# Zero products between the first transposes of LayerNorm 1, and the constants moved behind the first normalised pair

**Profile.** The page is one execution under the profiler, slowest core; times in us unless marked ns, Lnnn a source line. Parts: engine busy times, 40 slices in busy tenths (PEclk is TensorE's granted clock), DMA queues, the critical chain, the costliest instruction groups (busy, mean ns, idle before and its releaser), DMA issues.

```text
span 296.3 us, 4826 instructions; the slowest of 8 cores (291.9 to 296.3 us)
## 1 busy us (share of the span) xinstructions
PE 283.2 (96%) x1774; PEld 254.3 (86%) x1774; DVE 181.7 (61%) x434; ACT 142.1 (48%) x320; POOL 85.8 (29%) x90
## 2 busy tenths in 40 slices
PE   6699999999999998979999999999999999999996
PEld 2498888998899887969889999889998899889895
DVE  2839968724754765787645677557684676423443
ACT  2355446530664344676546557424574254604441
POOL 1538000330004203657244732104646122000000
PEclk9668999999999999988999999999999999999999
DMA  6980000038200002212112310001274002200001
GB/s 156 323 293 8 3 0 0 3 93 337 86 0 2 0 18 68 77 37 72 39 35 72 111 69 0 2 0 38 71 281 147 0 1 63 81 2 0 0 2 35
DMA packets 8390, 19.45 MB, mean 66 GB/s; under 512 B 1072, under 2 KB 1840, under 8 KB 7984
## 3 DMA queue, kind: packets, MB, share of 16 engines
q1 hardware_dynamic: 8080, 19.01, 19.8%
q10 hardware_dynamic: 288, 0.14, 0.3%
HBM read 16.53 MB, written 2.36 MB: 64 GB/s over the span
## 4 chain that ended last, share of the span: by engine, by line
PE 84%; DVE 6%; issue 5%; ACT 2%; DMA 2%; POOLq 0%; POOL 0%; ACTq 0%; DVEq 0%
PE bank L52 24%; PE bank L53 23%; PE bank L54 23%; PE bank L1031 5%; DMA mats<-in_c_mats 2%; PE bank L410 1%; PE bank L1088 1%; PE bank L518 1%; PE bank L1192 1%; DVE p_t L1529 1%; PE bank L1077 1%; PE bank L1043 1%; DVE y L335 1%; PE bank L348 1%; DVE prob L1517 0%
## 5 line engine op out<-in xcount | busy, mean ns | idle before, releaser
L953 POOL TENSOR_TENSOR w_split<-w_raw,w_split 128x512 fp32r<-128x512 f32 x26 | 33.4, 1289 | 36.0 <-ACT w_split L1320 36.0
L959 POOL TENSOR_SCALAR prob<-prob,inv_sum 128x128 f32<-128x128 f32 (+7 forms) x32 | 24.1, 752 | 62.3 <-DVE inv_sum L1627 62.3
L1346 ACT ACTIVATE prob<-prob,minus_max 128x128 f32<-128x128 f32 (+7 forms) x32 | 24.8, 775 | 28.0 <-DVE minus_max L1517 28.0
L52 PE MATMUL bank<-keys,q_abs 128*128 128x512 f32 (+2 forms) x88 | 32.4, 368 | 0.9 <-DVE q_abs L1491 0.9
L54 PE MATMUL bank<-keys,q_abs 128*128 128x512 f32 (+2 forms) x88 | 30.8, 350 | 0.0
L1529 DVE TENSOR_TENSOR p_t<-bank,p_t 128x384 fp32r<-128x384 f32 (+3 forms) x48 | 24.0, 530 | 11.0 <-ACT p_t L1361 10.8
L53 PE MATMUL bank<-keys,q_abs 128*128 128x512 f32 (+2 forms) x88 | 30.7, 349 | 0.0
L52 PE MATMUL bank<-p_t,value 128*128 128x512 f32 (+2 forms) x80 | 29.7, 371 | 0.4 <-DVE p_t L1529 0.4
L1513 DVE TENSOR_SCALAR bank<-bank 128x512 f32<-128x512 f32 (+3 forms) x48 | 26.9, 560 | 3.9 <-PE bank L54 2.7
L54 PE MATMUL bank<-p_t,value 128*128 128x512 f32 (+2 forms) x80 | 28.9, 361 | 0.0
L53 PE MATMUL bank<-p_t,value 128*128 128x512 f32 (+2 forms) x80 | 28.8, 360 | 0.0
(11 more groups left out here) (186 smaller groups left out, 739.0 us busy)
## 6 DMA issues: line engine op xcount, KB each, us to landing
w_raw<-in_wo SPq DMA_DIRECT2D x8, 256.0 KB, 2.8
w_dn_spill<-q_abs SPq DMA_DIRECT2D x1, 2048.0 KB, 11.0
q_abs<-w_dn_spill SPq DMA_DIRECT2D x1, 2048.0 KB, 8.7
raw_ug<-in_ug SPq DMA_DIRECT2D x3, 512.0 KB, 10.5
w_raw<-in_wv SPq DMA_DIRECT2D x6, 256.0 KB, 2.8
w_raw<-in_wq SPq DMA_DIRECT2D x6, 256.0 KB, 2.6
w_raw<-in_wk SPq DMA_DIRECT2D x6, 256.0 KB, 2.7
raw_dn<-in_dn SPq DMA_DIRECT2D x1, 1024.0 KB, 14.0
```

Source lines behind the costliest of these rows:

```text
L52: nc.tensor.matmul(out, lhs[HI], rhs[HI], start=start, stop=False, **kw)
L953: nc.gpsimd.tensor_tensor(split(*a, LO), w_raw[:, n % RAW, :], split(*a, HI).bitcast(F32), ALU.subtract).then_inc(w_lo, 1)
L959: nc.gpsimd.tensor_scalar(row, row, inv_sum[:, u % KT:u % KT + 1], 1.0, ALU.mult, ALU.mult)\
L1346: nc.scalar.activation(row, row, ACT.Exp, scale=-1.0, bias=minus_max[:, g:g + 1], accum_out=row_sum[:, g:g + 1]).then_inc(exp_done, 1)
```

**Timings so far.**

- median time, 3 runs: 297.81 us
- profiled execution: its time: 298.15 us
- profiled execution: span of the slowest core (core 5): 296.3 us
- spans of cores 0 to 7: 295.1, 291.9, 293.1, 294.8, 293.1, 296.3, 293.9, 292.3 us
- TensorE busy, core 5: 283.2 us, 96%
- VectorE, ScalarE, GpSimd busy, core 5: 181.7, 142.1, 85.8 us
- granted clock in 10 to 12 us, cores 0 to 7: 0.50, 1.00, 1.00, 0.50, 0.58, 0.50, 0.50, 1.00
- granted clock in 14 to 16 us, cores 0 to 7: 0.50, 1.00, 1.00, 0.50, 0.50, 0.50, 0.50, 0.50
- constants on VectorE, core 1 (four operations of 0.16 to 0.23 us): 5.16 to 5.67 us
- constants on VectorE, core 5: vectors at 4.94 us, matrices 7.23 to 7.60 us

**Computes.**

```python
def ffn(x):                       # SU_* are signs, Wscale_* are scales
    x = fwht(x * SU_ug) / 64      # normalised Walsh-Hadamard over 256
    up, gate = x @ W_up.T * Wscale_up * 64, x @ W_gate.T * Wscale_gate * 64
    x = fwht(silu(gate) * up * SU_dp) / 64
    return x @ W_down.T * (Wscale_dp * 64)

x = x + 0.5 * ffn(layernorm(x))           # x: 2 x 1024 x 256, float32
x = x + attention(layernorm(x))           # 16 heads of 128, causal, ALiBi, clip
x = x + 0.5 * ffn(layernorm(x))
```

**Change tried.** TensorE's first warm-up is four products in place of three. After the first transposes, and again after the first sign products, four zero products of 128 columns are added. All of them go to bank 1, which the second sign products are the first to use. On VectorE the step `consts` comes after `ln1_apply` 0 in place of before it.

```diff
-WARM_UP = 3
 PE_STEPS = [
-    ("warm_up",), ("ln1_turn", 0), ("had1", 0), ("ln1_turn", 1), ("had1", 1), ("up_gate", 0, 0), ("up_gate", 0, 1),
+    ("warm_up", 4, 512), ("ln1_turn", 0), ("warm_up", 4, 128), ("had1", 0), ("warm_up", 4, 128), ("ln1_turn", 1),
+    ("had1", 1), ("up_gate", 0, 0), ("up_gate", 0, 1),
...
 DVE_STEPS = [
-    ("zeros",), ("ln1_stats", 0), ("consts",), ("ln1_apply", 0), ("ln1_stats", 1), ("ln1_turn", 0), ("ln1_apply", 1),
+    ("zeros",), ("ln1_stats", 0), ("ln1_apply", 0), ("consts",), ("ln1_stats", 1), ("ln1_turn", 0), ("ln1_apply", 1),
...
-            def warm_up():
+            def warm_up(products, cols):
 
                 pe.wait_ge(zeros_set, 1)
                 zeros = own_x[:, :, :].rearrange("p t d -> p (t d)")
-                for _ in range(WARM_UP):
-                    nc.tensor.matmul(bank[0], zeros[:, 0:P], zeros, start=True, stop=True)
+                for _ in range(products):
+                    nc.tensor.matmul(bank[1][:, 0:cols], zeros[:, 0:P], zeros[:, 0:cols], start=True, stop=True)
...
                 if kind == "warm_up":
-                    warm_up()
+                    warm_up(*a)
```

**Forecast.** The slowest of eight cores sets the time: core 5, slowed by its clock drop, gives back nearly 4.4 us, less 0.5 and up to 1 us, leaving 3: 297.8 - 3 = 294.8 us, put at 295.1 for a possible drop; range 293.3 to 298.0.

**Effect.** New time over old: 0.9923, so faster.

| | before | after |
|---|---|---|
| median time (6 runs each, same chip) | 297.79 us (297.43 to 298.70) | 295.81 us (294.67 to 296.24) |
| ratio | | 0.9923, 95% interval 0.9906 to 0.994 |
| profiled execution: time, slowest span | 298.15 us, 296.3 us | 294.67 us, 292.9 us |
| spans, fastest to slowest core | 291.9 to 296.3 us | 291.5 to 292.9 us |
| start of the first 512-column up/gate product, by core | 16.35 to 20.50 us | 16.21 to 17.13 us |

The kernel is 1.98 us faster, 0.8%. The profiled execution after the change was the fastest of its six, so its own distance (298.15 to 294.67) is larger than that of the medians.

A forecast was written before the change was run, and what follows sets the result against it.

The forecast's parts named there:

- the clock is what the change acts on: At the start, TensorE on some cores drops to 0.5 (1.2 GHz), core 5 until about 19.6 us; the change reaches both gaps.
- the first pair would come earlier: Before the first transposes: with the constants behind the first normalised pair, y no longer waits for the matrices; core 5 waited 1.79 us.
- The fourth long product: In TensorE's first warm-up: adds at most 1.72 us and ends by 8.31 us, before the transposes of 8.39 us.
- Each group of short products: Before sign products and second transposes: four 128-column products cost 1.72 us at 1.2 GHz, 0.86 us at 2.4 GHz.
- That they would fit: The short products fit gaps of 1.11 us before the sign products and 0.98 us before the second transposes.
- The price of the moved constants: On VectorE: constants now follow the first pair and delay the second statistics and the chain behind by about 0.5 us.
- Core 5 was charged up to 1 us for starting later than core 1: At the start: core 5 pays up to 1 us of its gain because it still starts later than core 1.
- the two terms: Charges against core 5's gain: 0.5 us for the constants and up to 1 us for starting later than core 1.
- the gain itself: Whole kernel: core 5 gives back nearly 296.3 - 291.9 = 4.4 us; after the charges 3 us are left.
- one core that drops at the start: One of eight cores may still lose the clock, as core 7 did late; forecast set at 295.1 instead of 294.8 us.
- The strongest way to the other side: At the start: one core loses the clock anyway, short products cost 2.2 us, about 299.5 us; chance of slower 0.12.

The follow-up runs named there:

- the second trace of the changed kernel: Profile of the whole change run once more, unaltered, on a second chip, against the kernel before (297.89 us there): 295.87 us, ratio 0.9933.
- the other two kernels that ran on their chip: Whole change without the short products, 296.89 us, and the moved constants alone, 297.13 us; kernel before on that chip 297.85 us.
- the one of 326.22 us: One execution of the kernel before, nothing changed, in which cores of one die ran for long at a lower granted clock; 326.22 us.
- the one of 303.91 us: One execution of the changed kernel in which cores of one die ran for long at a lower granted clock; 303.91 us.

**Why the prediction was nearly right, and which step was off.**

The main cause: four short zero products in each of two gaps keep TensorE's granted clock at 1.00 (2.4 GHz) through the start. Two kernels on one chip that differ in them alone, both with three long products and the moved constants, took 294.61 us with them, with all eight cores at 1.00 up to 20 us, and 297.13 us without, when all eight fell to 0.50 (1.2 GHz). With the rest of the change in place and only the short products left out, the kernel took 296.89 us, five of eight cores fell to 0.50, and the slowest core began its first 512-column product at 19.2 us. With them, and the moved constants left out, it took 294.24 us on the same chip, and the last core began that product at 17.7 us.

- That the clock is what the change acts on was right. Before it, six of eight cores were granted 0.50 between 14 and 16 us; after it none was up to 20 us, in both traces of the changed kernel. The Trainium skill, in "TensorE: Matmul & The Clock Gate", Part 1, tells of two states of TensorE's clock, 1.2 GHz after idling and 2.4 GHz after sustained work. The trace agrees in the levels (0.50 and 1.00) and in the order: on the slowest core before the change 0.50 came after a wait of 1.79 us, and after the change, with no wait there above 0.87 us, it did not come. But like waits did not act alike: before the change two cores kept 1.00 through 1.11 us ahead of the first sign products and 0.93 to 0.98 us ahead of the second transposes, and a third lost it soon after the same two.
- That the first pair would come earlier was right, but it is worth little by itself: with the moved constants alone the kernel took 297.13 us against 297.85 us, and every core lost its clock in the stretch that follows, with waits such as 1.35 and 1.15 us on core 2. Its use seems to be as insurance. With the short products alone, and the wait ahead of the transposes as before, it took 296.96 us where the whole change took 295.87 us on the same chip; the times alone don't separate these two, but two cores fell, after waits of 1.92 and 1.94 us, while one with 1.71 us did not. That kernel lacks the fourth long product too, so which of the two shortened the wait enough is not told apart there.
- The fourth long product was taken to add up to 1.72 us and to end by 8.31 us. It cost less: the four ended at 6.67 to 7.75 us over the cores, and on core 5 all four took 5.99 us where three had taken 5.15 us. The change does without it as long as the constants are moved (294.61 us with three long products).
- Each group of short products was put at 0.86 us at 2.4 GHz and 1.72 us at 1.2 GHz. The groups took 1.05 to 1.06 us at 1.00, and 1.41 and 1.46 us on a core that had fallen. That they would fit was right: core 1 began its first sign products 1.72 us after its transposes with them and 1.74 us without.
- The price of the moved constants was put at 0.5 us on a core that had kept its clock. It was 0.42 us: core 1 began its first 512-column product at 16.77 us in place of 16.35 us. Its span grew by 0.3 us.
- Core 5 was charged up to 1 us for starting later than core 1. It paid 0.14 us (16.91 against 16.77 us), because its first pair no longer waited for the matrices: its transposes began at 7.27 us, those of core 1 at 7.32 us. With the constants, the two terms were 0.9 us too high for core 5, whose gain was put at 2.9 us and came out at 3.4 us. They made the forecast gain smaller, and so by luck hid a part of the miss that comes next.
- The term that was mis-sized is the gain itself. The prediction took 3 us, from the difference between the slowest core of one profile (296.3 us) and its best core (291.9 us). The two profiles bear it out for that core, 3.4 us, but the medians moved by 1.98 us, and the prediction of 295.1 us, which had allowed 0.3 us for one core that drops at the start, was 0.7 us too low. What was left out is a second loss of clock, far behind the start. Near 128 to 136 us TensorE waits up to 0.6 us and then 1.2 to 1.3 us for VectorE (ahead of lines 1008 and 1031). Every core has these waits in every trace, and on some the clock goes to 0.50 for 3 to 4 us. In each of the eight traces of this study between one and four cores did so, 22 of 64 in all, and the slowest core was always one of them. In the second trace of the changed kernel core 0 fell there and took 293.5 us, while cores 1 to 3 beside it took 291.7 to 292.4 us. With the start even on all cores this has a large part in who is last, and it stays. In five of the six executions behind the median the slowest core took 293.5 to 294.4 us at a mean clock of 0.984, the same as this core 0; for these executions there is no trace, so that it was the same stretch is read from the clock alone.
- Left out with it was a second handicap. The slowest cores of those five executions are all among cores 0 to 3, and these have it in both traces of the changed kernel: a stretch at clock 0.81 from about 21 us lasts until 35 to 37 us on them and ends by 29 us on cores 4 to 7. In the first of these traces core 0 did 36 products from 28 to 36 us at 0.82, and core 5, at 0.99, did 40. That the late loss hit cores 4 and 5 in that trace, and none of cores 0 to 3, fits with its time of 294.67 us, the fastest of the six.
- The strongest way to the other side was that a core loses its clock all the same and pays 2.2 us for the short products at 1.2 GHz; added to 297.8 us that is 300.0 us, and not the 299.5 us that was put down. In the changed kernel no core lost it at the start. Where cores did, the step was wrong in its size, and the core was still not slower than before. With the short products as the only part of the change, the slower of the two cores that fell got its sign products 1.74 us after its transposes, exactly as its neighbour at full clock did, and its second transposes 0.97 us later than the neighbour (3.14 against 2.17 us behind the sign products). Against this its clock was back before 14 us, where the slowest core before the change waited for it until 19.6 us. It began its first 512-column product at 18.74 us, against 20.50 us. So a core that has fallen seems to be helped too, as far as two cores of one trace tell: the other was back at 1.00 before 12 us.

What stays open: with one part left out the kernel did better against its kernel before (ratios 0.9884 and 0.9891) than the whole change did in either of its own sets of runs (0.9923 and 0.9933). The traces of those two parts, and of the other two kernels that ran on their chip, lack a stretch at clock 0.81 that all traces from the other sets have. So the difference may be the chip's. It isn't the chip's alone: on the chip on which the change was run again (0.9933), 7 of 16 executions of the kernel before (without the one of 326.22 us) had a core with a mean clock of 0.999 or 1.000, which leaves no room for such a stretch, and none of 5 of the changed kernel (without the one of 303.91 us) or of the 12 with the short products alone had one above 0.997. There the kernels with the short products may give back at 0.81 a part of what they win at the start; no run tells how much. And it can't be said whether the moved constants and the fourth product together cost a few tenths of a microsecond. The three were not run side by side.

**What to carry to other kernels.**

In a profile of several cores, compare the granted clock by stretch and by core before anything else: here it told six cores at half speed from two at full speed, all with the same program. Take waits of 1.0 to 1.4 us in a row as a risk and not as a certainty: with the short products left out, one core kept its clock through 1.40 and 1.15 us, and another lost it with 1.35 and 1.15 us. A few short products on zeros that fit into each such wait delayed nothing behind them here and held the clock on all eight cores, while a fourth long product ahead of the gaps did not do so without them (296.89 us, five cores fallen). When cores then end within a few tenths of each other, expect the next such gap, and not the best core of the old profile, to set the gain.

**What the runs showed of the hardware that was not expected.**

- A third level of the clock, 0.81. In the two traces of the changed kernel all eight cores go to it between 20.3 and 21.3 us of their own time. Core 1 in the second of them, and core 1 of the kernel with three long products in place of four, on another chip, 24 to 28 us:

```profile
24.00:28.00 4.00, 4.00 (x17) 3.33 (x16) 4.00 (x7) 1.32 (x3) 0.85 (x1) 0.81 0.01 2
```

```profile
24.00:28.00 4.00, 3.68 (x17) 2.65 (x16) 4.00 (x7) 0.95 (x2) 1.12 (x1) 1.00 0.01 2
```

  VectorE is busy for all of both stretches, both have 17 products, and at 1.00 TensorE has 0.32 us without work in the second, so less than the full difference in clock is lost. The Trainium skill, "TensorE: Matmul & The Clock Gate", Part 1 under "Seeing it yourself", has a "Peak-current limiter" of 13/16 that takes a whole die once three of its cores run dense products and holds while the load lasts. By that rule, the level (0.81) and the common start agree with the traces. Its duration does not: in the first trace of the changed kernel cores 4 to 7 were at 0.98 or more from 28 to 124 us and cores 0 to 3 from 36 us on, with TensorE busy for all of 28 to 60 us, and four traces on another chip show no 0.81 there at all. The measurement decides.
- The late loss of clock, stretches of core 5 in the first trace after the change, and of core 6 of the same die, which did not go to 0.50 (it was at 0.81 from about 125 to 129 us, hence its 0.88):

```profile
128.00:130.00 2.00, 1.20 (x7) 1.23 (x8) 1.02 (x5) 1.46 (x3) 0.37 (x1) 0.74 0.33 121
130.00:132.00 2.00, 2.00 (x11) 2.00 (x11) 1.53 (x5) 1.18 (x3) 2.00 (x3) 0.50 0.03 10
```

```profile
128.00:130.00 2.00, 1.48 (x12) 1.51 (x13) 0.82 (x4) 1.77 (x4) 0.66 (x1) 0.88 0.35 131
130.00:132.00 2.00, 2.00 (x19) 1.99 (x18) 1.84 (x6) 1.70 (x6) 2.00 (x3) 1.00 0.00 0
```

  From 130 to 132 us, both cores are busy all the time, one with 11 products and the other with 19. The same waits end differently. Core 0 and then core 1 in the second trace of the changed kernel, ahead of line 1031; core 0 fell to 0.50 and core 1 stayed at 1.00:

```profile
129.50 1.51 PE L1031 MATMUL bank<-mats,prob 128*128 128x128 f32 x6 [1.32 <-DVE p_t L1529]
```

```profile
129.15 0.84 PE L1031 MATMUL bank<-mats,prob 128*128 128x128 f32 x6 [1.33 <-DVE p_t L1529]
```

  Why one core falls and its neighbour doesn't stays open.
- The three long zero products took from 4.29 us to 5.49 us on different cores of one execution of the kernel before, with the same start at 1.44 us, while the granted clock stood at 1.00 throughout. The weight loads of these products tell when: on the core with 4.29 us they stand 0.85 us apart up to 4.17 us and then 0.54 us, and on one with 5.15 us they stay 0.85 us apart. So in this stretch the granted clock of the records is not the speed at which products run; that is read from the time from one product to the next.
